# The copies of the row maxima into q_stack are issued from ScalarE's queue instead of SyncE's

## The diff under test

`max_rows`, the transfer of one tile's maxima, is a step of ScalarE, eight in all. In `Plan` only its engine is another: its time stays 0.76, and all engines' orders are worked out anew.

```diff
-            last = [self.step("max_rows", i, "SP", 0.76, last)]
+            last = [self.step("max_rows", i, "ACT", 0.76, last)]
...
-                elif step == "max_rows":
-                    sp.wait_ge(*after("maxT_copy", n))
-                    if n == 0:
-                        sp.wait_ge(early_filled, 2 * 16)
-                        sp.wait_ge(late_filled, 2 * 16)
-                    sp.dma_start(q_stack[ROWS:ROWS + PARTS, n], max_T[:, n, :]).then_inc(max_rows[n], 16)
...
                 elif step == "maxT_copy":
                     act.wait_ge(*after("maxT", n))
                     copy(max_T[:, n, :], as_bf(MISC, 1)[0:PARTS * H, :], step)
+                elif step == "max_rows":
+                    act.wait_ge(*after("maxT_copy", n))
+                    if n == 0:
+                        act.wait_ge(early_filled, 2 * 16)
+                        act.wait_ge(late_filled, 2 * 16)
+                    nc.scalar.dma_start(q_stack[ROWS:ROWS + PARTS, n], max_T[:, n, :]).then_inc(max_rows[n], 16)
```

## The computation

```python
x = x + 0.5 * ffn(layernorm(x))      # ffn: blockwise MXFP4 fake-quant of x and of the weight, x_q @ w_q.T + bias
x = x + attention(layernorm(x))      # 16 heads of 8, causal
x = x + 0.5 * ffn(layernorm(x))

def attention(x):
    q, k, v = (heads(x @ W.T) for W in (Wq, Wk, Wv))
    logits = where(causal_mask, -max_float, einsum('bhqd,bhkd->bhqk', q, k) * Dh ** -0.5)
    e = exp(logits - max(logits, axis=-1))
    return merge(einsum('bhqk,bhkd->bhqd', e / sum(e), v)) @ Wo.T
```

## The kernel as it stood

| | |
|---|---|
| time, median of 3 runs | 154.36 us (154.28 to 155.68) |
| profiled execution: time, span of its slowest core | 154.44 us, 152.9 us |
| spans of the 8 cores | 149.2 to 152.9 us |
| busy: PE, DVE, ACT, POOL | 71%, 65%, 51%, 30% |
| longest chain, by engine | PE 51%, issue 12%, DVE 9%, DMA 8%, ACT 7%, SPq 7% |
| DMA queue q1 (SyncE's), q10 (ScalarE's) | 11968 packets, 288 packets |

### One profiled run, no edit

The page is one execution under the profiler, slowest core; times in us unless marked ns, Lnnn a source line. Parts: engine busy times, 40 slices in busy tenths (PEclk is TensorE's granted clock), DMA queues, the critical chain, the costliest instruction groups (busy, mean ns, idle before and its releaser), DMA issues.

```text
span 152.9 us, 4396 instructions; the slowest of 8 cores (149.2 to 152.9 us)
## 1 busy us (share of the span) xinstructions
PE 107.9 (71%) x1379; PEld 75.7 (50%) x1379; DVE 99.6 (65%) x269; ACT 78.7 (51%) x173; POOL 45.8 (30%) x119
## 2 busy tenths in 40 slices
PE   0021378488855937999999999999798787955232
PEld 0010246255544625665877777777576565733021
DVE  4799996800991852489985967896835770226870
ACT  3773327444315525538555767676778968620010
POOL 7662222400207201511313132353434212602200
PEclk9999999758999997799999999999999999995555
DMA  2588888645464663226400000000000000110001
GB/s 39 144 195 173 171 173 169 129 134 174 107 193 117 174 155 94 76 43 185 119 2 10 3 0 8 4 0 4 5 8 2 4 2 4 34 39 0 17 0 51
DMA packets 12278, 11.33 MB, mean 74 GB/s; under 512 B 7504, under 2 KB 10320, under 8 KB 12256
## 3 DMA queue, kind: packets, MB, share of 16 engines
q1 hardware_dynamic: 11968, 11.05, 29.3%
q10 hardware_dynamic: 288, 0.00, 0.1%
HBM read 5.64 MB, written 2.10 MB: 51 GB/s over the span
## 4 chain that ended last, share of the span: by engine, by line
PE 51%; issue 12%; DVE 9%; DMA 8%; ACT 7%; SPq 7%; POOL 2%; POOLq 1%; ACTq 0%; DVEq 0%
PE exp L835 16%; PE pv L835 12%; PE top L835 12%; PE misc L835 6%; SPq L471 4%; DMA q_stack<-max_T 3%; ACT probs L634 3%; PE misc L975 3%; DMA qk_scratch<-qk_parts 3%; DMA delta<-L_ffn_delta_w 2%; SPq L466 2%; ACT qk_parts L565 1%; PE misc L983 1%; POOL b_rstd L528 1%; ACT zT L565 1%
## 5 line engine op out<-in xcount | busy, mean ns | idle before, releaser
L812 DVE TENSOR_REDUCE neg_max<-top 128x2 f32<-128x768 f32 (+3 forms) x44 | 47.6, 1122 | 21.4 <-PE top L835 21.2
L634 ACT ACTIVATE probs<-exp 128x512 f32<-128x512 f32 (+1 forms) x88 | 45.2, 557 | 23.1 <-PE exp L835 22.6
L835 PE MATMUL exp<-q_stack,k_stack 128*128 128x128 bf16 x320 | 29.3, 223 | 9.5 <-DMA q_stack<-max_T 6.3
L543 POOL TENSOR_SCALAR_AFFINE_SELECT probs<-probs 128x512 f32<-128x512 f32 x32 | 20.1, 636 | 48.7 <-ACT probs L634 48.6
L835 PEld LDWEIGHTS exp<-q_stack,k_stack 128*128 128x128 bf16 x320 | 19.7, 98 | 19.0 <-issue 16.8
L835 PE MATMUL top<-k_stack,q_stack 128*128 128x512 bf16 (+3 forms) x128 | 27.4, 302 | 1.0 <-DMA k_stack<-qk_scratch 0.7
L835 PE MATMUL pv<-probs,values 128*32 128x128 f32 x640 | 23.1, 278 | 1.1 <-POOL probs L543 0.7
L835 PE MATMUL top<-causal,ident_bf 128*128 128x128 bf16 (+2 forms) x88 | 21.6, 246 | 0.0
L835 PEld LDWEIGHTS pv<-probs,values 128*32 128x32 f32 x640 | 16.2, 111 | 4.8 <-issue 3.1
L835 PEld LDWEIGHTS top<-k_stack,q_stack 128*128 128x128 bf16 x128 | 11.4, 98 | 8.2 <-issue 3.2
L835 PEld LDWEIGHTS top<-causal,ident_bf 128*128 128x128 bf16 x88 | 8.7, 98 | 0.4
(11 more groups left out here) (125 smaller groups left out, 159.6 us busy)
## 6 DMA issues: line engine op xcount, KB each, us to landing
q_stack<-qk_scratch SPq DMA_DIRECT2D x8, 288.0 KB
k_stack<-qk_scratch SPq DMA_DIRECT2D x24, 96.0 KB
q_stack<-q_stack SPq DMA_DIRECT2D x1, 1344.0 KB
k_stack<-k_stack SPq DMA_DIRECT2D x1, 1344.0 KB
qk_scratch<-qk_parts SPq DMA_DIRECT2D x3, 384.0 KB, 3.9
x_in<-L_attn_x SPq DMA_DIRECT2D x3, 128.0 KB, 2.9
qk_scratch<-qk_parts SPq DMA_DIRECT2D x2, 192.0 KB, 4.6
out<-x_in SPq DMA_DIRECT2D x3, 128.0 KB, 1.8
```

What stands on the lines that cost most here:

```text
L543: G.affine_select(out=own, in_=own, compare_op=ALU.is_ge, fill=0.0, base=0, pattern=[[0, HG], [1, P]], channel_multiplier=-1).then_inc(don ...
L634: nc.scalar.activation(probs[:, group % GROUPS_KEPT, start:start + width], EXP[scores.index(n) % len(EXP)][:, 0:width], ACT.Exp, scale=SCALE)\
L812: V.tensor_reduce(neg_max[:, i, heads[0]:heads[0] + BANKS_EACH * len(heads)], by_bank[:, :, 0:len(heads) * width].rearrange("p b (h k) -> ...
L835: return nc.tensor.matmul(out, lhsT, rhs, start=start, stop=True, skip_group_check=True)
```

## Measured

Slower: a run takes 11.5% more time than it did.

| | before | after |
|---|---|---|
| time, median | 154.32 us (154.14 to 155.68) | 172.7 us (171.54 to 172.92) |
| ratio, 95% interval | | 1.1155 (1.1074 to 1.1235) |
| spans of the 8 cores, profiled execution | 149.2 to 152.9 us | 165.3 to 171.2 us |
| PE / DVE / ACT busy, slowest core | 107.9 / 99.6 / 78.7 us | 111.9 / 100.9 / 79.5 us |

A forecast was written before the change was run, and what follows sets the result against it. Between 40 and 60 us the kernel was taken as bound by hand-overs, TensorE idling for row maxima, not by a full engine. The sum was 154.4 - 4.7 + 1 + 1.2, about 151.9 us, range 148.5 to 156.5.

The forecast's parts named there:

- the term for the planner: Planner counts 0.13 instead of 2.3 for the landing, places scores too early on TensorE, which waits: 1.2 us added, an estimate.
- the strongest way to a slower kernel: TensorE waits a further 2 us or so for most of eight tiles: about 157 us; slower by over 1% 0.23.
- The gain from landing: Maxima of tiles 0 and 1 land earlier for TensorE, freeing about 1.3 and 3.4 us: at most 4.7.
- the 6.35 us of waits: TensorE's two idle waits for row maxima between 40 and 60 us, 2.96 and 3.39 us.
- The cost of the issues: ScalarE pays eight issues, 0.42 to 0.9 us each; 1 us of that put on the path.
- Half idle: ScalarE was taken as half idle, so only 1 us of its eight issues was put on the path.

## Afterwards

### Why the prediction was wrong

It forecast 151.9 us, a gain of 2.4 us; 172.7 us was measured, 18.4 us more than before.

**The main cause: the planner took the transfer for finished after 0.13 us instead of 2.3 us.** Its lag hangs on the engine's name "SP"; moving the step to ScalarE dropped it, and every engine got another order. With the issue left on SyncE and only this number changed the kernel took 173.34 us (one execution), as much as with the change; with the issue on ScalarE and the lag given back it took 157.2 us (one execution).

**How the orders cost the time.** Two ways show in the traces. (1) As planned, tile 0's output took the shared PSUM bank `misc` ahead of tile 2's maxima, and VectorE did thirteen maxima of later tiles (14.68 us) before the 0.28 us product that frees it; ScalarE stood idle for 14.50 us. Freeing the bank early gave back about 5 us (167.5 us, 8.1% above before). (2) Scores stood ahead of the products that VectorE needs, and TensorE waited for the transfers with the products behind: 5.33 us for tile 1, with VectorE idle for 9.77 us, where the kernel before had 3.39 and 3.29 us. With the bank freed early, putting four products ahead of these scores took 3.9 to 12.4 us off VectorE's idle time on every core, and the median from 167.5 to 165.6 us, a difference inside the intervals; so the idle time is shown, and what it cost in the end is not. The two are not a full account. With all orders of the kernel before kept and only the issue moved to ScalarE the kernel took 160 to 162 us, some 4 us less than 165.6. Two differences between these two kernels are on record, and neither is priced: in the one of 165.6 us TensorE waited 1.85 to 4.58 us for tile 2's maxima on every core, in the other on one core alone, 0.95 us; and TensorE's granted clock from 70 to 90 us was 0.83 to 0.91, against 1.00.

**The step that failed** was the term for the planner, 1.2 us, and with it the strongest way to a slower kernel, 157 us. Both named the missing lag, rightly, but priced it as further waits of some 2 us per tile on an otherwise unchanged schedule. This list scheduler with another number gave another schedule: which step takes a shared bank first, and what stands behind a wait, cost more than the wait. TensorE's own waits for the maxima, in total 2.1 to 6.3 us on the eight cores before, came to 5.7 to 9.6 us; on the slowest cores 6.3 became 8.9.

**The gain from landing, 4.7 us, was not there.** Its first half held: the issue follows the copy at once, after 0.07 us for tile 1 instead of 1.80. Its second half assumed that a transfer on a queue of its own lands 3.26 us after its issue begins, as a 2 KB transfer did at the start of the kernel; these are 12 KB, beside the loads of the stacks. On the slowest core they landed after 4.48 and 6.47 us; with no load in flight one landed in 2.38 us. Tile 1's transfer took 4.57 to 6.47 us on the eight cores. From SyncE's queue before, it took 3.22 to 3.68 us on five cores and 5.34 us, the value that the gain was worked out from, on the slowest alone; with the issue on SyncE and the wrong lag it took 2.71 to 5.09 us. So this transfer, beside the loads, landed later from ScalarE's queue than from SyncE's; why is open. The Trainium skill, in "DMA: Bandwidth & Descriptors", section "Issuing engines are not separate DMA queues", says that transfers from the scalar and sync engines run on the same 16 DMA engines and interleave; the trace agrees with 6.47 us. Also, the 6.35 us of waits that the gain was taken from were those of the worst core: before the change the eight cores waited 2.1 to 6.3 us for the maxima.

**The cost of the issues, put at 1 us, was about 7 us in the orders of the kernel before.** The price of one issue lay inside its bounds: it took 0.42 us, from a transfer of 0.5 KB, to 0.9 us for each of the eight, and they took 0.73 us, the first one up to 1.36. Wrong was how much of that stands on the path. A second transfer of the same rows on ScalarE, added to the kernel before, took it to 161.4 us (4.6%), and moving the real ones with all orders kept cost 4.4%, in which later landings may have a part. "Half idle" was an average: behind six of the eight copies ScalarE's next exp began 0.16 to 0.38 us after the copy's start in the kernel before, and 1.22 to 1.57 us after it with the second transfer (one core, 6.2 us in all); in the one looked at closely TensorE had no free bank of scores until that exp ran. The same section of the Trainium skill calls the sequencer's time to initiate a transfer usually small relative to the transfer; here it was 0.73 us of 2.38 us, and ScalarE's exp stood behind it. The costs do not add: the changed kernel (172.7 us) is no slower than the wrong lag alone (173.34 us). That ScalarE has the idle time for the issues in the new orders would explain it; no run shows this, and the two kernels' orders differ.

### What to carry to other kernels

When a change moves a step in a kernel whose orders are computed, print the new orders and compare them before pricing anything: a constant tied to an engine's name can go with it, and the schedule is then another one. Look in it for who takes a shared buffer first and how long until it is freed, and for what stands behind each wait on a transfer. An issue placed between two steps of a half idle engine can cost its full time, and the overlap of the two steps, wherever the next step is already ready; and here a second queue did not bring a small transfer past the bytes in flight. Before taking a wait of the slowest core as the gain, look whether the other cores have it too.

### What the runs showed of the hardware that was not expected

- In the changed kernel the issue of one 12 KB transfer (48 rows of 256 bytes) held ScalarE for 0.73 us, and 1.22 to 1.36 us for the first one. With such an issue between them, an exp began 1.28 us after the copy ahead of it had begun, instead of 0.16.
- The same small transfer landed 2.38 us after its issue began with no load in flight, and after 4.48 and 6.47 us (8.26 and 8.35 us on two cores of the kernel that kept the orders of before) beside the stacks' loads, though these were in another queue. From the queue of the loads themselves it took 3.22 to 3.68 us on five cores.
